# Layer 0 of a two-layer graph network: another order of score units, turns and copies inside a step

**Profile.** One profiled execution on the slowest core, in us unless ns is written; L12 is line 12 of the kernel. 1 busy time (PEld: TensorE's weight loads), 2 busy tenths in 40 slices (PEclk: granted clock), 3 DMA queues, 4 the chain that ended last, 5 costly groups with the idle time before them and its releaser, 6 DMA issues. The chain is left out here.

```text
span 836.9 us, 18979 instructions
## 1 busy us (share of the span) xinstructions
PE 775.5 (93%) x6516; PEld 606.2 (72%) x6516; DVE 627.9 (75%) x1084; ACT 608.1 (73%) x918; POOL 144.2 (17%) x242
## 2 busy tenths in 40 slices
PE   2888899998999997999999999998979999999995
PEld 2566677776777875777777777776558888888885
DVE  3888989886989987789998998999654354464644
ACT  0565698895889887789978988988587646466561
POOL 5311013002202202110310220012432212122120
PEclk9799999998999998999999999999989999999998
DMA  7655520030002003000200300000000000000000
GB/s 211 181 200 201 192 50 2 2 40 4 1 2 40 1 2 42 2 2 12 29 2 2 39 2 2 1 2 1 1 1 1 2 1 25 0 25 0 25 1 26
DMA packets 56397, 28.73 MB, mean 34 GB/s; under 512 B 49904, under 2 KB 54256, under 8 KB 54256
## 3 DMA queue, kind: packets, MB, share of 16 engines
q1 hardware_dynamic: 56304, 27.53, 12.5%
HBM read 25.43 MB, written 2.10 MB: 33 GB/s over the span
## 5 line engine op out<-in xcount | busy, mean ns | idle before, releaser
L715 ACT COPY pt<-turn_ps 128x512 f32<-128x512 f32 x360 | 198.1, 589 | 95.8 <-PE turn_ps L487 95.3
L487 PE MATMUL turn_ps<-ident,prob 128*128 128x128 f32 x2048 | 262.2, 276 | 0.5 <-ACT pt L715 0.5
L707 ACT ACTIVATE prob<-prob,neg_max 128x2048 f32<-128x2048 f32 x128 | 257.1, 2011 | 4.8 <-DVE neg_max L882 4.8
L487 PEld LDWEIGHTS turn_ps<-ident,prob 128*128 128x128 f32 x2048 | 234.7, 142 | 25.4 <-DVE pt L904 1.9
L468 PE MATMUL score_ps<-k_hl,q_hl 128*128 128x512 f32 x512 | 179.1, 444 | 17.3 <-DVE neg_max L882 16.7
L882 DVE CUSTOM_DVE_ANT_0 prob<-score_ps,mask,neg_max 128x1024 f32<-128x1024 f32 x128 | 164.2, 1283 | 19.0 <-issue 18.2
L882 DVE CUSTOM_DVE_ANT_0 prob<-score_ps,mask 128x1024 f32<-128x1024 f32 x128 | 155.9, 1218 | 18.9 <-PE score_ps L468 11.5
L539 PE MATMUL o_ps<-pt,raw_v 128*32 128x256 f32 x2048 | 129.3, 389 | 10.7 <-issue 10.3
L468 PEld LDWEIGHTS score_ps<-k_hl,q_hl 128*128 128x128 f32 x512 | 81.4, 194 | 63.0 <-DVE neg_max L882 40.5
L539 PEld LDWEIGHTS o_ps<-pt,raw_v 128*32 128x32 f32 x2048 | 62.6, 111 | 69.4 <-issue 36.0
L904 DVE COPY pt<-turn_ps 128x512 f32<-128x512 f32 x152 | 99.4, 684 | 16.6 <-PE turn_ps L487 16.5
(11 more groups left out here) (89 smaller groups left out, 591.7 us busy)
## 6 DMA issues: line engine op xcount, KB each, us to landing
adj_in<-in_adj SPq DMA_DIRECT2D x16, 1024.0 KB, 5.6
raw_q<-in_x SPq DMA_DIRECT2D x8, 256.0 KB, 3.8
raw_k<-in_x SPq DMA_DIRECT2D x8, 256.0 KB, 5.2
raw_v<-in_v SPq DMA_DIRECT2D x8, 256.0 KB, 5.3
x_raw<-in_x SPq DMA_DIRECT2D x1, 2048.0 KB, 8.2
out<-attn SPq DMA_DIRECT2D x3, 512.0 KB, 2.9
out<-attn SPq DMA_DIRECT2D x2, 256.0 KB, 2.2
w_raw<-in_w SPq DMA_DIRECT2D x1, 256.0 KB, 4.4
```

What stands on the lines that cost most here:

```text
L487: mm = pe.transpose(turn_ps[bank_of(k, u)][:, j * P:(j + 1) * P], prob[:, (k % 2) * QT + i, (g * TG + j) * P:(g * TG + j + 1) * P], ident[:])
L707: nc.scalar.activation(prob[:, slot, :], prob[:, slot, :], ACT.Exp, bias=neg_max[:, r, 1:2], scale=-1.0, accum_out=row_sum[:, r:r + 1]).th ...
L715: nc.scalar.copy(pt[:, g * TG:(g + 1) * TG, i * P:(i + 1) * P], turn_ps[bank_of(k, u)][:].rearrange("p (a b) -> p a b", a=TG)).then_inc(ac ...
```

**Old kernel.**

| what | before |
|---|---|
| median time | 842.14 us |
| profiled execution, its own time | 838.73 us |
| span of that execution | 836.9 us |
| PE busy | 775.5 us (93%) |
| VectorE busy | 627.9 us (75%) |
| ScalarE busy | 608.1 us (73%) |
| busy from 200 to 300 us (steps of layer 0): PE, VectorE, ScalarE | 100.00, 91.02, 86.71 us |
| granted PE clock from 200 to 300 us | 1.00 |
| busy from 700 to 836 us (layer 1): PE, VectorE, ScalarE | 126.57, 66.71, 70.16 us |

**Reference program.**

```python
# layer 0: masked attention, N = 2048 nodes, 8 heads of 32 columns, fp32
q = x.reshape(n, 8, -1).transpose(1, 0, 2) * SCALE
k = x2.reshape(n, 8, -1).transpose(1, 0, 2)
vv = v.reshape(n, 8, -1).transpose(1, 0, 2)
scores = jnp.where(adj > 0, jnp.einsum('hnd,hmd->hnm', q, k), NEG_FILL)
out = jnp.einsum('hnm,hmd->hnd', jax.nn.softmax(scores, -1), vv)
x = _layernorm(x + out.transpose(1, 0, 2).reshape(n, -1))
# layer 1: attention by cosine similarity of x @ W.T under the same mask, then a second layernorm
```

**Change tried.** Three lists put the same operations at other places of a step, and the table of turns that VectorE copies is another one. Both tables give VectorE 19 of the 64 turns of eight steps; ScalarE copies the rest. Entry 0 of the table is step 0 (and 8), entry 1 is step 1, and so on. A letter in a list is skipped in steps which have no such operation (F and O in odd steps, P in all but four steps of eight, a C that the table gives to the other engine).

```diff
-    PE_ORDER = "V0 V1 V2 V3 S12 T0 T1 S13 T2 T3 F T4 T5 P T6 T7 S20 S21"
+    PE_ORDER = "V0 V1 V2 V3 S12 T0 T1 T2 S13 T3 T4 F T5 P S20 T6 T7 S21"
-    ACT_ORDER = "O0 C0 C1 C2 C3 C4 C5 E0 C6 C7 E1"
+    ACT_ORDER = "C0 C1 O0 C2 C3 C4 C5 E0 C6 C7 E1"
-    DVE_ORDER = "M0 M1 M2 C1 C2 C3 M3 C4 F0 P0 C5 C6 C7"
+    DVE_ORDER = "M0 M1 C1 M2 M3 F0 P0 C5 C6 C7"
-    DVE_UNITS = [(6, 7), (3, 5, 6), (5, 6), (4, 6, 7), (5, 6), (7,), (1, 6, 7), (3, 5, 6)] * 2
+    DVE_UNITS = [(6, 7), (5, 6, 7), (6, 7), (6, 7), (5, 7), (5, 6, 7), (5, 6), (1, 6, 7)] * 2
```

**Predicted.** VectorE's list was taken to set the step, with PE waiting for M0. Per head 1.2 less 1.15, plus up to 0.3 us, gave 0 to 2.5 us over eight heads: no change forecast, 842.5 us, range 830 to 851 us.

**After the run.** The edit cost 0.56% of the run time.

| | before | after |
|---|---|---|
| median time (7 executions of each, taken together) | 842.14 us | 846.97 us |
| ratio of after to before, 95% interval | | 1.0056 [1.0032, 1.0080] |
| profiled execution, its own span | 836.9 us | 845.5 us |
| VectorE waits for a score unit (PE L468), 75 us to the end of layer 0 | 10.0 us in 8 | 26.1 us in 44 |
| VectorE busy / ScalarE busy | 627.9 / 608.1 us | 630.1 / 602.3 us |

The two spans differ by 8.6 us and the medians by 4.8 us: the profiled execution of before took 838.73 us, less than the median. The medians carry the verdict; the traces are used step by step. Of the ten executions of the kernel with C5 ahead of P0 in step 5 alone, one of 1937.19 us is left out of its ratio (the nine others took 840.48 to 844.51 us, with a median of 842.36 us).

The account below looks back on a forecast made before the run.

Parts of the forecast that it names:

- The step of the prediction that failed is its first: Layer 0: VectorE works almost without pause between M0s and PE waits for M0 before S12, so VectorE's list sets the step.
- step 5 would grow by about 1.2 us: Step 5, VectorE: P0's 0.99 us wait stays and two more 0.6 us copies come behind it, about 1.2 us added.
- steps 1 and 7 would gain 0.25 and 0.2 us: VectorE, steps 1 and 7: C3 no longer waits 0.90 and 0.76 us before M3; 0.25 and 0.2 us gained.
- step 6 would gain 0.7 us: Step 6, VectorE: one copy less (0.6 us) and perhaps no 0.33 us wait; about 0.7 us gained.
- T2 ahead of S13 would cost 0.1 us in some steps: PE's list: T2 before S13 may make M3 wait 0.1 us in some steps, up to 0.3 us a head.
- The balance "1.2 less 1.15": Sum per head: step 5's 1.2 us less 1.15 gained, plus up to 0.3; 0 to 0.3 us.
- The way to the other side that was named: S21 stops waiting for P0's copy, PE runs ahead, VectorE's 11.1 and 6.8 us waits mostly vanish: about 829 us; faster 0.37.

**Why the prediction came out as it did.**

The main cause of the measured outcome (842.14 to 846.97 us, ratio 1.0056) is step 5 of each head, where VectorE makes three copies of turns behind P0 (its copy of the next head's queries or keys) instead of one. P0 waits there for PE's P and starts 6.29 us after M0 before the change and 6.20 us after it, so two more copies behind it make VectorE's next M0, its first unit of step 6, late: from M0 to M0 step 5 took 9.13 us instead of 8.02. PE needs that M0 before it can fill S12, its first score unit of step 6. Before the change S12 began 0.86 us after the end of M0; after it 0.06 us, and PE stood 0.34 us for it. Step 6 on PE grew from 7.87 to 8.35 us.

With two of the three copies given to ScalarE the changed kernel took 840.22 us (0.9983 [0.9964, 1.0003] of before). With one of them put ahead of P0 in that step alone, and nothing else altered, it took 842.46 us, where the kernel before took 840.08 us on the same chip (1.0026), and its heads took 66.18 us, as before the change (66.21), instead of 66.59. With the two copies added to the kernel before, under its old lists, it took 847.47 us (1.0081).

- The step of the prediction that failed is its first: that PE waits for M0 ahead of S12 and so VectorE's list sets the step. In the kernel before, PE did not wait there. Through the second to seventh head, away from the loop's return, S12 began 0.24 to 0.86 us after the end of M0, where 0.06 us is enough, and from 200 to 330 us the profile shows no wait of PE at all. Steps with the same work for PE took the same time there (steps 1 and 7: 7.63 and 7.64 us; steps 0 and 6: 7.86 and 7.87 us), whatever VectorE waited for. So it was PE's own work that made up the 66.2 us of a head, as far as its modelled rows show, and VectorE could lose time but hardly gain any: three other arrangements that showed no wait of PE (two copies given to ScalarE, VectorE's old list and table under the new lists of the others, one copy ahead of P0) gave heads of 66.13, 66.29 and 66.18 us. The Trainium skill (Perfetto Trace Analysis, Identifying the Most-Contended Engine) says that a matmul's busy share is no good measure of how near PE is to its limit; so PE's 100.00 us of 100 alone do not show this, and the rows of S12 and the equal steps do.
- That step 5 would grow by about 1.2 us: right on VectorE, where it grew by 1.11 us. What reached PE is what went beyond the room ahead of S12: 1.11 less 0.80 us (0.86 less 0.06) is 0.31 us, near the 0.34 us that PE stood.
- That steps 1 and 7 would gain 0.25 and 0.2 us, as C3 no longer waits ahead of M3 (0.90 and 0.76 us): almost nothing came of it. Step 7 took 7.54 us instead of 7.61. Step 1 got shorter by 0.39 us, but step 0 got longer by 0.36 us, and together they took 15.45 us instead of 15.48; the two took 8.05 and 7.42 us as well with C3 still ahead of M3, under the new lists of PE and ScalarE. The wait itself was read rightly: VectorE's list is worked through strictly in order, so a copy that isn't ready holds the M3 behind it. The Trainium skill (Perfetto Trace Analysis, Per-engine timelines) says that VectorE's queue is strictly first in, first out; the 0.76 us ahead of C3, with S13 already filled, agree. But it was a wait of an engine that PE did not wait for.
- That step 6 would gain 0.7 us, from one copy less and a wait of 0.33 us: it took 0.54 us less from M0 to M0, but most of that is the late M0 at its start. In the kernel before with two more copies in step 5, step 6 got shorter by 0.41 us with its own list and copies unaltered. Steps 5 and 6 together took 0.57 us more, where 0.5 was forecast.
- That T2 ahead of S13 would cost 0.1 us in some steps, or at most 0.3 us a head: M3 did wait 0.36 instead of 0.17 us in step 0, and the copies of T6 and T7 came later, but step 1 gave this back.
- The balance "1.2 less 1.15", 0 to 0.3 us a head, came near the measured 0.38 us in part by luck. Of the 0.45 us that steps 1 and 7 were to gain, 0.10 us came (0.03 in steps 0 and 1, 0.07 in step 7); 0.10 us which was not in the sum came in steps 2 to 4, and nothing was lost for T2. Over seven heads 0.38 us is 2.7 us, and the last head, which has no P, took 0.76 us more (59.07 against 58.31 us; 58.77 us with VectorE's old list and table under the new lists of the others, so part of it comes with those). So the steps account for about 3.4 us of the 4.8 us between the medians, and the interval of the ratio reaches from 2.7 to 6.7 us. The rest is not settled: the first head and the steps at the return of the loop differ by a few us between any two traces.
- The way to the other side that was named, that S21 no longer stands waiting for P0's copy and PE runs ahead, did not happen. From 200 to 330 us PE showed no wait ahead of S21 before the change, so there was none to give up, and P0 started at the same place in step 5 (6.20 us after M0).
- PE's new list, suspected because M3's waits had grown, is not the cause: with the old PE list the changed kernel took 850.24 us (1.0104), and with the new lists of PE and ScalarE under VectorE's old list and table 841.81 us (1.0011 [0.9991, 1.0030]), not to be told from before.

**What to carry to other kernels.**

Before summing up an engine's list, ask whether the next engine waits for it. An idle time that stands there in every step, now with this releaser and now with "issue", may be no wait; what tells is how long after its predecessor's end an instruction begins. Where S12 began 0.24 us or more after M0, PE was not waiting, and shorter waits on VectorE gained next to nothing.

In an engine that works in order, look for the instruction that waits for another engine at a fixed place of the step. Work ahead of it is free up to the length of its wait. Work behind it makes the engine late by its full time, and the kernel loses what goes beyond the room of the next engine: 1.20 us of copies cost a head 0.63 us. 19 copies were 19 copies in both kernels, and their places made the difference. Before moving work ahead of such an instruction, look at who waits for it: a copy moved ahead of P0 made step 5 shorter by 0.5 us, and in step 4 the same move held PE for 0.51 us.

**What was not expected of the hardware.**

Where the loop returns to its start the kernel loses more than the change moved. At the first return the two steps around it took 11.48 and 12.16 us after the change, where such steps take 8.06 and 7.41 us elsewhere in that trace, and 11.49 and 11.87 us before it, against 7.70 and 7.81; a return comes twice in an execution. On PE after the change the value matmuls of that place (timeline):

```profile
194.48 0.94 PE L539 MATMUL o_ps<-pt,raw_v 128*32 128x256 f32 x3 [3.33 <-issue]
197.28 3.63 PE L539 MATMUL o_ps<-pt,raw_v 128*32 128x256 f32 x29 [1.86 <-issue]
```

PE stands 3.33 and then 1.86 us without a wait that the profile shows, and the granted clock over this step (195.0 to 207.2 us) was 0.74 on the mean, between its two levels of 1.2 and 2.4 GHz, against 1.00 (2.4 GHz) in the step after. The Trainium skill (Runtime: NRT & Kernel Launch, Instruction fetch mechanics) says that a taken branch to a far target makes the engine wait until the instructions there are fetched. The idle time lies at the place of the branch, which agrees; no run here took the loop away.
